# Four raw buffers for the weight splits, and other queues and steps for three transfers, in a layer with attention and routed experts

### What does this kernel compute?

```python
xn = _layernorm(x)
# attention: a linear recurrence for each of 16 heads
q, k, v = proj(Wq), proj(Wk), proj(Wv); k = k / norm(k)
gamma = sigmoid(W_gamma * k.mean(-1) + b_gamma)
lam = sigmoid(W_lambda * k.mean(-1) + b_lambda)
rho = (1 - lam) * gamma
S = rho * S + (1 - rho) * outer(v, k)      # a scan over the tokens
y = q @ S                                   # then @ Wo.T
# feed-forward: one shared expert, and the two best of 8 for each token
h = gelu(xn @ w1.T + b1); h @ w2.T + b2     # 256 -> 1024 -> 256
out = x + attention(xn) + shared(xn) + sum of sel_w * expert(xn)
```

### What does the change do?

VectorE's raw pieces go to four buffers instead of two; the four lie in memory that the attention's decays use later, so the loads wait until the gates are computed and the first decays wait until all pieces are split. The 44 splits are placed anew, 4, 2, 4, 2, 2 and then 3 a step, the last in step 14 instead of 15. The sixteen DMAs that spread the products are issued by Pool, all before its loop over the units, instead of by SyncE two a step in steps 4 to 11. The output is cleared by eight DMAs in steps 5 to 12 instead of one in step 12, and the waits count eight. The two buffers of the split piece stay.

```diff
--- before.py
+++ after.py
@@ -38,7 +38,8 @@
 
 
 SPLIT = 28
-SPLITS = (3, 1, 3, 2, 1, 4) + (3,) * (NS - 6)
+SPLITS = (4, 2, 4, 2, 2) + (3,) * (NS - 6)
+AHEAD = 4
 
 MU = 4
 MC = -(-NR // MU)
@@ -171,6 +172,7 @@
         msum, mdif, vsum, mean, var, std = (stmp[:, (6 + k) * NC:(7 + k) * NC] for k in range(6))
         rstd, nmean = ([stmp[:, (12 + 2 * k + p) * NC:(13 + 2 * k + p) * NC] for p in range(2)] for k in range(2))
         eps4 = stmp[:, 16 * NC:17 * NC]
+        raw_later = [mem[:, m * PW:(m + 1) * PW] for m in range(AHEAD)]
         zg, gl = mem[:, 0:1024], mem[:, 1024:2048]
         rho, omr, rTs, PTs = (mem[:, 2048 + k * 512:2560 + k * 512] for k in range(4))
         nrm = omr
@@ -209,7 +211,7 @@
         gathered = sems("gathered0", "gathered1")
 
         raw_in, w_stored = sems("raw_in0", "raw_in1"), sems("w_stored0", "w_stored1")
-        later_in, later_stored = sems("later_in0", "later_in1"), sems("later_stored0", "later_stored1")
+        later_in, later_stored = [sem(f"later_in{m}") for m in range(AHEAD)], sems("later_stored0", "later_stored1")
         w_cast, w_split, b1_in, b2_in = sems("w_cast", "w_split", "b1_in", "b2_in")
         w_in = [sem(f"w_in{q}") for q in range(PIECES)]
 
@@ -243,10 +245,8 @@
                 return w_all[e, :, 0:KD * FF].rearrange("p (k f) -> p k f", k=KD)[:, :, q * U:(q + 1) * U]
             return w_all[e, :, q * PW:(q + 1) * PW]
 
-        def raw_part(n):
-            if n % PIECES < PIECES // 2:
-                return raw[n % 2][:, :].rearrange("p (k f) -> p k f", k=KD)
-            return raw[n % 2][:, :]
+        def by_half(n, to):
+            return to.rearrange("p (k f) -> p k f", k=KD) if n % PIECES < PIECES // 2 else to
 
         def tile_of(i):
             t = i - A0
@@ -292,14 +292,12 @@
 
             def load_piece(n):
                 if n < PIECES * (NE + 1):
-                    wait(sp, w_split, n - 1)
-                    sp.dma_start(raw_part(n), piece_of(n)).then_inc(later_in[n % 2], 16)
-
-            of_head = prod_d.rearrange("(n k) t -> k n t", k=H)
-            to_head = rec_d.rearrange("n (h r) w -> h n r w", r=DK)
-            heads = [(a, h) for a in range(KD) for h in range(HH)]
-            load_piece(SPLIT)
-            load_piece(SPLIT + 1)
+                    wait(sp, w_split, max(SPLIT, n - AHEAD + 1))
+                    sp.dma_start(by_half(n, raw_later[n % AHEAD]), piece_of(n)).then_inc(later_in[n % AHEAD], 16)
+
+            sp.wait_ge(rho_ready, 2)
+            for n in range(SPLIT, SPLIT + AHEAD):
+                load_piece(n)
             n = SPLIT
             for i, pieces in enumerate(SPLITS):
                 if i == 1:
@@ -313,17 +311,11 @@
                     sp.wait_ge(w_split, n + 1)
                     sp.dma_start(wsp[(n - PIECES) // PIECES, n % PIECES], hl[n % 2][:, :].bitcast(F32)).then_inc(
                         later_stored[n % 2], 16)
-                    load_piece(n + 2)
+                    load_piece(n + AHEAD)
                     n += 1
-                if i == 4:
-                    sp.wait_ge(rows_stored, 32)
-                if 4 <= i < 12:
-                    for a, h in heads[2 * (i - 4):2 * (i - 3)]:
-                        sp.dma_start(to_head[h][:, :, R_P + a * P:R_P + (a + 1) * P],
-                                     of_head[a * HH + h].unsqueeze(1).broadcast_to([NT, DK, P])).then_inc(
-                            prod_spread, 16)
-                if i == 12:
-                    sp.dma_start(out_tiles[:, :, :], zeros[:, 0, :].unsqueeze(1).broadcast_to([P, NT, D])).then_inc(
+                if 5 <= i < 5 + B:
+                    own = slice(NC * (i - 5), NC * (i - 4))
+                    sp.dma_start(out_tiles[:, own, :], zeros[:, 0, :].unsqueeze(1).broadcast_to([P, NC, D])).then_inc(
                         out_cleared, 16)
 
             def piece_ready(n):
@@ -366,7 +358,7 @@
             def load_raw(n):
                 if n < SPLIT:
                     wait(pool, w_split, n - 1)
-                    pool.dma_start(raw_part(n), piece_of(n)).then_inc(raw_in[n % 2], 16)
+                    pool.dma_start(by_half(n, raw[n % 2][:, :]), piece_of(n)).then_inc(raw_in[n % 2], 16)
 
             def split(n):
                 load_raw(n + 1)
@@ -421,7 +413,7 @@
 
             def add_sequence(b):
                 pool.wait_ge(res_done, NC * (b + 1))
-                pool.wait_ge(out_cleared, 16)
+                pool.wait_ge(out_cleared, 16 * B)
                 wait(pool, added, 32 * (A0 + NC * (b + 1) - NS))
                 pool.dma_start(out_tiles[:, NC * b:NC * (b + 1), :], res[:, NC * b:NC * (b + 1), :],
                                accum_op=ALU.add).then_inc(summed, 16)
@@ -441,6 +433,13 @@
                 split(n)
             pool.wait_ge(pad_stored, 32)
             pool.wait_ge(kp_cleared, 2)
+            of_head = prod_d.rearrange("(n k) t -> k n t", k=H)
+            to_head = rec_d.rearrange("n (h r) w -> h n r w", r=DK)
+            pool.wait_ge(rows_stored, 32)
+            for a in range(KD):
+                for h in range(HH):
+                    pool.dma_start(to_head[h][:, :, R_P + a * P:R_P + (a + 1) * P],
+                                   of_head[a * HH + h].unsqueeze(1).broadcast_to([NT, DK, P])).then_inc(prod_spread, 16)
             tile = 0
             for i in range(NU + 1):
                 if NS <= i + 2 < NU:
@@ -549,6 +548,7 @@
                 p = t % 2
                 if t == 0:
                     act.wait_ge(rho_ready, 2)
+                    act.wait_ge(w_split, PIECES * (NE + 1))
                     act.wait_ge(rows_stored, 32)
                     act.wait_ge(prod_spread, 16 * H)
                     for q in range(2):
@@ -1054,7 +1054,7 @@
                     return
                 k = i - NS
                 if k == 0:
-                    dve.wait_ge(out_cleared, 16)
+                    dve.wait_ge(out_cleared, 16 * B)
                     for m in range(MC):
                         dve.wait_ge(meta_in[m], 16)
                 wait(dve, added, 32 * (k - 1))
@@ -1068,15 +1068,16 @@
                 m = n - PIECES
                 if n == SPLIT:
                     dve.wait_ge(w_split, SPLIT)
-                dve.wait_ge(later_in[n % 2], 16 * ((n - SPLIT) // 2 + 1))
+                of = raw_later[n % AHEAD]
+                dve.wait_ge(later_in[n % AHEAD], 16 * ((n - SPLIT) // AHEAD + 1))
                 if n < SPLIT + 2:
                     dve.wait_ge(w_stored[m % 2], 16 * (m // 2))
                 else:
                     dve.wait_ge(later_stored[n % 2], 16 * ((n - SPLIT) // 2))
-                dve.tensor_copy(hl[n % 2][:, 0:PW], raw[n % 2][:, :]).then_inc(w_cast, 1)
+                dve.tensor_copy(hl[n % 2][:, 0:PW], of).then_inc(w_cast, 1)
                 dve.wait_ge(w_cast, n + 1)
-                dve.tensor_tensor(hl[n % 2][:, PW:2 * PW], raw[n % 2][:, :], hl[n % 2][:, 0:PW].bitcast(F32),
-                                  ALU.subtract).then_inc(w_split, 1)
+                dve.tensor_tensor(hl[n % 2][:, PW:2 * PW], of, hl[n % 2][:, 0:PW].bitcast(F32), ALU.subtract)\
+                    .then_inc(w_split, 1)
 
             def scores_low(t):
                 p = t % 2
@@ -1162,7 +1163,7 @@
                     count()
                 if i == 4:
                     place()
-                if i < NS:
+                if i < len(SPLITS):
                     for n in range(SPLIT + sum(SPLITS[:i]), SPLIT + sum(SPLITS[:i + 1])):
                         split(n)
                 if t is not None:
```

### What did one profiled run look like?

The page is one execution under the profiler, slowest core; times in us unless marked ns, Lnnn a source line. Parts: engine busy times, 40 slices in busy tenths (PEclk is TensorE's granted clock), DMA queues, the critical chain, the costliest instruction groups (busy, mean ns, idle before and its releaser), DMA issues. The chain is left out here.

```text
span 1026.1 us, 20806 instructions
## 1 busy us (share of the span) xinstructions
PE 885.6 (86%) x8228; PEld 845.7 (82%) x8228; DVE 663.4 (65%) x1010; ACT 445.6 (43%) x878; POOL 472.9 (46%) x427
## 2 busy tenths in 40 slices
PE   2889679955586775699999999999999999999995
PEld 2878579955586775699989999999999999999995
DVE  6554277922253526487988888878789788883331
ACT  4667465522232332253544544544445445344441
POOL 5366550077750010134554565746546466464433
PEclk9999889987788897799999999999999999999998
DMA  9999965487877697556777775586686764673320
GB/s 320 157 363 373 366 237 180 167 144 124 123 170 198 183 316 278 210 160 231 252 198 255 192 264 177 159 276 169 206 270 183 250 186 120 172 209 97 62 30 1
DMA packets 105680, 206.00 MB, mean 201 GB/s; under 512 B 23840, under 2 KB 69424, under 8 KB 101488
## 3 DMA queue, kind: packets, MB, share of 16 engines
q1 hardware_dynamic: 64176, 104.33, 34.7%
q0 software_dynamic: 26688, 40.81, 18.8%
q10 hardware_dynamic: 14720, 59.52, 15.6%
HBM read 132.37 MB, written 78.26 MB: 205 GB/s over the span
## 5 line engine op out<-in xcount | busy, mean ns | idle before, releaser
L643 PE MATMUL ps_low<-xT_hi,wf 128*128 128x256 f32 x880 | 258.4, 294 | 86.7 <-issue 64.9
L582 ACT ACTIVATE g_sb<-ps_low,b1f 128x256 f32<-128x256 f32 x440 | 183.1, 472 | 264.8 <-PE ps_low L645 243.2
L434 POOL DMA_INDIRECT out<-yb,meta_all x78 | 144.6, 1854 | 246.9 <-DVE yb L1064 171.6
L747 PE MATMUL ps_o<-wf,g_hi 128*128 128x256 f32 x880 | 252.5, 287 | 0.8 <-DVE yb L1061 0.8
L645 PE MATMUL ps_low<-xT_hi,wf 128*128 128x256 f32 x880 | 253.1, 288 | 0.0
L644 PE MATMUL ps_low<-xT_lo,wf 128*128 128x256 f32 x880 | 253.0, 287 | 0.0
L643 PEld LDWEIGHTS ps_low<-xT_hi,wf 128*128 128x128 f32 x880 | 173.7, 197 | 92.4 <-issue 70.0
L748 PE MATMUL ps_o<-wf,g_hi 128*128 128x256 f32 x880 | 247.2, 281 | 0.0
L749 PE MATMUL ps_o<-wf,g_lo 128*128 128x256 f32 x880 | 247.1, 281 | 0.0
L644 PEld LDWEIGHTS ps_low<-xT_lo,wf 128*128 128x128 f32 x880 | 173.6, 197 | 0.0
L645 PEld LDWEIGHTS ps_low<-xT_hi,wf 128*128 128x128 f32 x880 | 173.0, 197 | 0.0
(11 more groups left out here) (172 smaller groups left out, 1312.8 us busy)
## 6 DMA issues: line engine op xcount, KB each, us to landing
mem<-decay_d ACTq DMA_DIRECT2D x32, 1024.0 KB, 5.4
wf<-wsp SPq DMA_DIRECT2D x64, 512.0 KB, 5.6
wsp<-hl SPq DMA_DIRECT2D x44, 512.0 KB, 7.1
rec<-rec_d ACTq DMA_DIRECT2D x32, 640.0 KB, 7.3
rec_d<-mem SPq DMA_DIRECT2D x8, 2048.0 KB, 9.2
raw<-w_all SPq DMA_DIRECT2D x44, 256.0 KB, 7.0
wsp<-hl POOLq DMA_DIRECT2D x20, 512.0 KB, 6.8
raw<-w_all POOLq DMA_DIRECT2D x28, 256.0 KB, 7.2
```

The costliest lines, as they stand in the source:

```text
L434: pool.indirect_dma_start(out[:, :], id_of(k, h), yb[k % 2][:, h, :], None, bounds_check=TOK - 1, oob_is_err=False, compute_op=ALU.add)\
L582: act.activation(g_sb[:, j, :], low[:, j // 2, (j % 2) * U:(j % 2 + 1) * U], ACT.Gelu_apprx_tanh, bias=b1f[:, j:j + 1]).then_inc(gelu_done, 1)
L643: pe.matmul(dst, lh, rh, start=(k == 0), stop=False)
L747: pe.matmul(dst, g_hi[p][:, j, own], wh, start=(j == 0 and m == 0), stop=False)
```

### How long did it take before?

| | |
|---|---|
| median of three runs | 1023.5 us (1022.63 to 1029.22) |
| the profiled execution | 1028.0 us, span 1026.1 us |
| PE busy | 885.6 us (86%) |
| DVE busy | 663.4 us (65%) |
| ACT busy | 445.6 us (43%) |
| POOL busy | 472.9 us (46%) |
| moved by DMA | 206.00 MB, mean 201 GB/s |
| mean granted TensorE clock | 0.947 |

### Did it help?

Faster: a run takes 3.1% less time than it did.

The changed kernel takes 993.1 us (median), 0.969 of the kernel before (95% interval 0.966 to 0.973), whose median over all runs beside it was 1025.4 us. The profiled execution took 995.6 us, span 993.5 us, at a mean granted clock of 0.957. PE's busy time did not change (886.2 us after, 885.6 us before): what went is idle time of PE.

The account below looks back on a forecast made before the run. The prediction took VectorE's wait for raw pieces of the weights to bound the kernel where the change acts. A gain of 43 us from 215 to 440 us, less 5 for crowded products, gave 1023.5 - 38 = 985 us, range 952 to 1010.

Parts of the forecast that it names:

- VectorE's waits for raw pieces hold PE back in the shared units: Shared units: VectorE sat 125.4 us in 20 waits for raw pieces, 1.8 us for the split piece's store; PE follows.
- The buffers save 2 to 3 us a step: Steps with three splits: second raw wait goes, third stays, shorter by about 1 us; 2 to 3 us a step.
- More comes from traffic: Spread leaves SP's queue for a time when DMA engines are half idle (0.54 against 0.78); early stores land in 3.7 us.
- The forecast took 43 us out of the 225 us: From 215 to 440 us, 11.4 steps: 80 us under scatters, 87 us for 6.7 steps, 15 us reload; 182, gain 43.
- The forecast's own steps: From 215 to 440 us: 4.7 steps at 17 us under the scatters, 6.7 at 13 us, and 15 us for the reload.
- The products crowded into the early steps give back 5 us: Steps 2 to 5: the product transfers crowded there give back 5 us of the 43 us gain.
- The forecast's strongest way to end slower: Sixteen product transfers saturate DMA engines ahead of the scatters; stores 4 us later in ten steps: 1040 us; slower by over 1%: 0.04.
- the sum of -38 us: Whole kernel: gain of 43 us from 215 to 440 us less 5 us for crowded products, 1023.5 - 38 = 985 us.

### Why was the prediction right in sum and wrong in two terms?

The main cause of the measured 3.1% is that the products' spread was moved out of the steps in which Pool's scatters run, ahead of them and off SP's queue. With everything else of the change in place and the spread put back into steps 4 to 11 on SP, the kernel took 0.991 of before; with it moved, 0.969. Progress is timed by the start of ScalarE's xT_hi, once for each unit of 256 tokens, the mark of that unit. The stretch between the marks of units 7 and 15 took 173.1 us with the spread put back and 120.7 with it moved, paid for with a stall of about 20 us in step 2.

The 52.4 us between these two are not the spread's alone: the clear in eight parts meets it there. With the spread on SP and the clear in one part the same eight units took 153.8 us, 33.1 more than in the changed kernel. The scatters last 83 us in either kernel. For the three steps from unit 7 to unit 10 the kernel before took 79.1 us, the one with only new buffers and list 79.4, the changed one 52.4. From unit 10 to unit 15 it was 81.5, 74.3 and 68.3 us, so a smaller part of the gain lies behind the scatters of the kernel before, where half of its spread still ran.

- *VectorE's waits for raw pieces hold PE back in the shared units, and more raw buffers leave the wait for the store.* Right. The wait before a split was 125.4 us for raw pieces before and is 85.5 us for stores after. With only the four raw buffers and the new list of splits the kernel took 0.987 of before, VectorE waiting 115.2 us for stores.
- *The buffers save 2 to 3 us a step.* Too high with the spread in place: in that run eight units took 153.8 us instead of 160.6, 0.9 us each, list and buffers together. With the spread moved, two buffers in place of four cost 134.6 - 120.7 = 13.9 us over eight units, 1.7 us each. So the buffers pay more with the spread out of the way, and even then less than forecast.
- *More comes from traffic, as the spread leaves SP's queue for a time with idle DMA engines.* Right, and larger than forecast. The forecast took 43 us out of the 225 us between 215 and 440 us. Between the marks of units 7 and 17, nearly the same stretch, the kernel before took 214.5 us and the changed one 154.1: 60.4 us. Of these, 39.9 lie in the eight units under or behind the scatters and 20.5 in the last two shared steps. For the latter, taking the splits out of step 15 went with 9.6 us (53.9 to 44.3 us with the new buffers and list alone) and the clear in eight parts with 10.3 more. The forecast's own steps were near: 17 us each under the scatters (measured 18.2 over four), 13 behind them (11.7 to 12.9), 41 for the last two with the reload (33.4). But it counted 11.4 steps in the 225 us. The trace has 532 and 515 matmuls of the two layers there, at 96 a unit 10.9 steps, which makes the forecast gain about 7 us too small.
- *The products crowded into the early steps give back 5 us.* This is the step that failed: they gave back 20.5. Sixteen transfers of 256 KB go out from Pool within 10.6 us, taking 16.6 us to land (median), and step 2, just then, has four splits, of which VectorE waited for a store in each: 4.4, 6.0, 6.0 and 4.1 us. From 188 to 208 us a store landed in 11.1 us (median), where the kernel before had 3.7 in these steps. The DMA engines were taken to be half idle there, and on average they were (0.54 busy); 4 MB in 30 us nearly fill them (0.84 busy and 283 GB/s from 190 to 215 us). The forecast's strongest way to end slower was this saturation, with each store 4 us later in ten steps; the stores did come 7 us later, but in one step, and the two after it took the free 11.7 us each.

Since 17.4 us too little gain in the one term and 15.5 us too little loss in the other nearly cancel, and the marks before unit 3 lie 7.8 us later in the profiled execution (5.5 of it in the first stage, whose work no edit changes), the sum of -38 us came out near the -32.6 us of the profiled spans. That nearness is in good part luck.

*Time or queue?* Both count, each in its own place. With the spread issued early but by SP, the middle was nearly as good as in the changed kernel (125.1 us for the eight units), but SP took 34.4 us to issue it, the next store was issued only after it, and the kernel took 0.989. With the spread on Pool's queue but among the scatters, step 2 was free and three later steps took 28 to 38 us; the kernel took 0.981, where late on SP it took 0.991. Of the four, only early and on the other queue gives 0.969. The Trainium skill, in "DMA: Bandwidth & Descriptors", section "Queues, rings and completion order", says that each DMA engine goes round robin between its queues, a packet at a time. The trace of the changed kernel agrees: from 188 to 208 us Pool's queue moved 3.16 MB and SP's 2.64 MB side by side, and SP's stores landed in 11.1 us (median). The 38.8 us that VectorE waited for one store, with the sixteen issued by SP, are another matter: the store was ready at 185 us, issued at 215.6 and landed some 10 us later, so most of the wait lay in SP's order of issue, ahead of the DMA engines.

*What it did not show.* The steps under the scatters still take 15 to 20 us, also with four split buffers (125.0 us for eight units), with the DMA engines full (0.93 and more) at 157 to 187 GB/s. That the scatters themselves, with their tiny rows, fill the engines is only argued: no kernel was run without them. That the clear in parts helps at the end is read from the two kernels with the spread late on SP, one with the clear whole and one with it in parts, where it cost 19.3 us in the middle; with the spread moved it was not run by itself.

### What carries over to other kernels?

Ask of every bulk transfer what else is on the DMA engines when it runs. Here it paid to move one away from a stretch of scatters even at the price of a stall of 20 us elsewhere. Made on the queue of the stores that are waited for, the same move gave up two thirds of the gain (0.989 instead of 0.969); and the step that it went into had four splits, as many as any step has. A deeper ring of input buffers can hand the wait to the next ring, so read which buffer is freed last before counting its wait as a gain. When a profiled stretch is cut into steps by one recurring instruction, every experiment can be compared stretch by stretch, which showed here two errors that nearly cancelled in the total.

### What did the hardware show that was not expected?

- The same sixteen transfers of 256 KB took 10.6 us to issue from Pool and 34.4 us from SP, all in a row. Issued two at a time in the kernel before, SP needed 1.6 to 1.7 us for two, so SP is not slow as such; what holds it in the long row is not shown. The DMA table counts 8336 fewer packets on SP's queue in the changed kernel and 1280 more on Pool's, for about the same 4.2 MB:

```profile
q1 hardware_dynamic: 55840, 100.14, 34.1%
q0 software_dynamic: 27968, 45.01, 21.0%
```

  Before, the queues had 64176 and 26688 packets. The packets' time went from 34.7% of 1026.1 us to 34.1% of 993.5 us on the one and from 18.8% to 21.0% on the other, 17 us less and 16 us more: fewer packets, but about the same time on the engines.
- Spread and scatters cost more together than apart. With both, eight units took 157.7 us with the spread on Pool's queue and 173.1 us on SP's, or 153.8 with the clear in one part; apart, the stall of 20 us and the 120.7 us of the eight units make 141.
